# Constant rows, weight loads and a stage border moved between the first layernorm and the projection of a two-layer transformer kernel

## The edit

GpSimd sets the rows of QP to zero after meeting 1, during the layernorm, and then issues the loads of WV and the first three WA once the first four x tiles are normalized; when all 16 are, it sets all 32 rows of each half of KP to -1 (before, ScalarE set one row to -1 and 31 to zero). The queries' other rows are zero there. Meeting 2 between layernorm and projection is gone, and every later meeting has a number one lower; in its place TensorE waits for the last copied tile of the layernorm and VectorE for the last transpose. ScalarE's square writes its unused output to LNJ, so that the grid TG can be made among the constants. ScalarE empties V tiles 0 to 7 before the first sine and 8 to 15 before the second. The rest of the renumbering is cut.

```diff
@@ -1,6 +1,7 @@
 import dataclasses as _dc
 from collections import namedtuple
 from contextlib import ExitStack
+import struct
 import numpy as np
 import concourse.bass as bass
 import concourse.mybir as mybir
@@ -98,12 +99,15 @@
     g.iota(k.CIX, pattern=[[1, 128]], base=0, channel_multiplier=0,
            allow_small_or_imprecise_dtypes=True)
     g.drain().then_inc(s.iota, 1)
-
-
-def act_zero_rows(k, dst, a, n):
-    zero = k.ZCOL[a:a + 32, :].unsqueeze(2).broadcast_to((32, 4, T // 2))
-    for b in range(0, n, 4):
-        k.se.activation(dst[a:a + 32, b:b + 4, :].bitcast(F32), zero, AF.Copy, bias=0.0)
+    g.iota(k.TG, pattern=[[1, T]], base=0, channel_multiplier=0,
+           allow_small_or_imprecise_dtypes=True).then_inc(k.s_prj.grid, 1)
+
+
+def pool_rows(k, dst, value):
+    for a in (32, 96):
+        for b in range(0, dst.shape[1], 4):
+            rows = k.ge.memset(dst[a:a + 32, b:b + 4, :].bitcast(F32), value)
+    return rows
 
 
 def act_consts(k):
@@ -111,8 +115,6 @@
     k.se.wait_ge(s.seed, 1)
     k.se.activation(k.ln4, k.ln4, AF.Ln)
     k.se.activation(k.pi4, k.pi4, AF.Arctan).then_inc(s.act, 1)
-    for a in (32, 96):
-        act_zero_rows(k, k.QP, a, 16)
     k.se.wait_ge(s.lamd, 16)
     k.se.activation(k.LAMB[:], k.LAMB[:], AF.Sigmoid).then_inc(s.act, 1)
 
@@ -229,7 +231,7 @@
     for j in range(4 * g, 4 * g + 4):
         if j >= 2:
             e.wait_ge(s.sq, NT * l + j - 1)
-        e.activation(k.qA[:, (j % 2) * D:(j % 2) * D + D], k.XT[l][j], AF.Square,
+        e.activation(k.LNJ[:, j % 2, :], k.XT[l][j], AF.Square,
                      accum_out=k.ssq[:, j:j + 1]).then_inc(s.sq, 1)
 
 
@@ -465,29 +467,49 @@
 
 
 
+MINUS_ONES = struct.unpack("<f", struct.pack("<I", 0xBF80BF80))[0]
+
+
+def pool_ln(k, s, p):
+    pool_rows(k, k.QP[:], 0.0).then_inc(p.zr, 1)
+    k.ge.wait_ge(s.xn, 4)
+    k.ge.dma_start(out=k.WV, in_=k.h["wv0"][:, :, :]).then_inc(p.wv, 16)
+    for n in range(3):
+        pool_wa(k, p, n)
+    k.ge.wait_ge(s.xn, NT)
+    pool_rows(k, k.KP[:], MINUS_ONES)
+
+
+def pool_wa(k, s, n):
+    k.ge.dma_start(out=k.WA[:, n % 3, :, :], in_=k.h["wqk"][n]).then_inc(s.wa[n % 3], 16)
+
+
 def pool_proj(k, s):
-    g = k.ge
-    g.dma_start(out=k.WV, in_=k.h["wv0"][:, :, :]).then_inc(s.wv, 16)
-    for n in range(10):
-        if n >= 3:
-            g.wait_ge(s.pj, 4 * (n - 2))
-        g.dma_start(out=k.WA[:, n % 3, :, :], in_=k.h["wqk"][n]).then_inc(s.wa[n % 3], 16)
-        if n == 2:
-            g.iota(k.TG, pattern=[[1, T]], base=0, channel_multiplier=0,
-                   allow_small_or_imprecise_dtypes=True).then_inc(s.grid, 1)
+    for n in range(3, 10):
+        k.ge.wait_ge(s.pj, 4 * (n - 2))
+        pool_wa(k, s, n)
 
 
 def act_tables0(k, s):
     e = k.se
-    for a in (32, 96):
-        act_zero_rows(k, k.KP, a, 4)
-        e.drain()
-        e.activation(k.KP[a:a + 1, :, :], k.ZCOL[a:a + 1, :].unsqueeze(2).broadcast_to((1, 4, T)), AF.Copy, bias=-1.0)
     e.wait_ge(s.arg, 1)
     e.activation(k.invc, k.invc, AF.Exp).then_inc(s.sin, 1)
-    for i in range(2):
-        e.wait_ge(s.arg, i + 2)
-        e.activation(k.KQ, k.KQ, AF.Sin).then_inc(s.sin, 1)
+    act_v0(k, s, 0, 8)
+    act_sin0(k, s, 0)
+    act_v0(k, s, 8, NT)
+    act_sin0(k, s, 1)
+
+
+def act_sin0(k, s, i):
+    k.se.wait_ge(s.arg, i + 2)
+    k.se.activation(k.KQ, k.KQ, AF.Sin).then_inc(s.sin, 1)
+
+
+def act_v0(k, s, a, b):
+    for j in range(a, b):
+        k.se.wait_ge(s.pv, j + 1)
+        k.se.activation(k.V0[:, j, :, 0:64], k.psA[:, 2 + j % 2, 0:256].rearrange("p (a d) -> p a d", a=4),
+                        AF.Copy, bias=0.0).then_inc(s.ve, 1)
 
 
 def dve_tables0(k, s):
@@ -537,6 +559,7 @@
 def pe_proj(k, s):
     t = k.te
     t.wait_ge(s.wv, 16)
+    t.wait_ge(k.s_ln.cp, NT)
     for j in range(NT):
         if j >= 2:
             t.wait_ge(s.ve, j - 1)
@@ -575,10 +598,6 @@
 def act_proj(k, s):
     e = k.se
     act_tables0(k, s)
-    for j in range(NT):
-        e.wait_ge(s.pv, j + 1)
-        e.activation(k.V0[:, j, :, 0:64], k.psA[:, 2 + j % 2, 0:256].rearrange("p (a d) -> p a d", a=4),
-                     AF.Copy, bias=0.0).then_inc(s.ve, 1)
     for a in range(40):
         sc = 1.0 if a < 8 else 32.0 ** -0.5
         e.wait_ge(s.pj, a + 1)
@@ -593,6 +612,7 @@
 
 def dve_proj(k, s):
     v = k.ve
+    v.wait_ge(k.s_ln.tp, NT)
     v.memset(k.V0[:, :, :, 64:65], 1.0)
     dve_tables0(k, s)
     for a in range(40):
@@ -618,6 +638,7 @@
     for n in range(10):
         sy.wait_ge(s.rp, 4 * n + 4)
         if n >= 2:
+            sy.wait_ge(s.zr, 1)
             sy.wait_ge(s.bt, 4 * n - 4)
         done = s.qd[n % 2]
         for e in range(2):
@@ -1865,24 +1886,23 @@
     t = k.te
     k.meet(t, 1)
     pe_ln(k, k.s_ln, 0)
+    pe_proj(k, k.s_prj)
     k.meet(t, 2)
-    pe_proj(k, k.s_prj)
-    k.meet(t, 3)
     pe_attn(k, k.s_att)
     pe_wo(k, k.s_wo)
+    k.meet(t, 3)
+    pe_ffn(k, k.s_ffn)
...
@@ -1944,9 +1962,9 @@
     g = k.ge
     pool_consts(k)
     k.meet(g, 1)
+    pool_ln(k, k.s_ln, k.s_prj)
+    pool_proj(k, k.s_prj)
     k.meet(g, 2)
-    pool_proj(k, k.s_prj)
-    k.meet(g, 3)
     pool_attn(k, k.s_att, k.q)
     g.wait_ge(k.s_att.pv, len(steps0()))
     g.wait_ge(k.s_att.y, 64)
...
@@ -2074,13 +2091,14 @@
     k.QP = ar.bf(16, T)
     XT0 = [ar.th[:, o:o + 2 * D].bitcast(F32) for o in
            [63488 + 2 * D * j for j in range(11)] + [8 * T + 2 * D * j for j in range(5)]]
+    k.LNJ = ar.th[:, 26624:30720].bitcast(F32).rearrange("p (a b) -> p a b", a=2)
     k.WA, k.WV = ar.bf(3, 8, 128), ar.bf(8, 256)
     k.COSA, k.SINA = ar.bf(T), ar.bf(T)
     k.ST, k.BT = ar.bf(2, T), ar.bf(2, T)
     k.T1a, k.QS, k.SQ0 = ar.bf(2, 512), ar.bf(2, 512), ar.bf(2, 512)
     k.invc, k.KMX, k.KMT = ar.f32(1), ar.f32(4), ar.f32(4, 4)
     k.XNT4 = k.qBb[:, 0:4 * D].rearrange("p (a b) -> p a b", a=4)
-    k.TG, k.ARG, k.KQ = k.qA[:, 0:T], k.qB[:, 0:T], k.qC[:, 0:T]
+    k.TG, k.ARG, k.KQ = k.qA[:, 768:768 + T], k.qB[:, 0:T], k.qC[:, 0:T]
     k.T2a = k.qA[:, 0:1024].rearrange("p (a b) -> p a b", a=2)
     k.LT = k.qB[:, 0:1024].rearrange("p (a b) -> p a b", a=2)
     XTOP = ARENA_N - 8 * (T + XO)
```

More of the change, by code:

```diff
@@ L1867, in pe_program @@
     pe_ln(k, k.s_ln, 0)
+    pe_proj(k, k.s_prj)
     k.meet(t, 2)
-    pe_proj(k, k.s_prj)
-    k.meet(t, 3)
     pe_attn(k, k.s_att)
     pe_wo(k, k.s_wo)
+    k.meet(t, 3)
+    pe_ffn(k, k.s_ffn)
     k.meet(t, 4)
-    pe_ffn(k, k.s_ffn)
+    pe_lin(k, k.s_lin)
     k.meet(t, 5)
-    pe_lin(k, k.s_lin)
-    k.meet(t, 6)
     for l in range(2):
         pe_qkv1(k, k.s_qkv1, k.s_wt, l)
+        k.meet(t, 6 + 3 * l)
+        pe_loc(k, k.s_loc, l)
         k.meet(t, 7 + 3 * l)
-        pe_loc(k, k.s_loc, l)
-        k.meet(t, 8 + 3 * l)
         pe_mlp(k, k.s_mlp, k.s_wt, l)
         if l == 0:
-            k.meet(t, 9)
+            k.meet(t, 8)
     for j in range(12, 16):
@@ L1894, in act_program @@
     act_ln(k, k.s_ln, 0, k.FM0)
+    act_proj(k, k.s_prj)
     k.meet(e, 2)
-    act_proj(k, k.s_prj)
-    k.meet(e, 3)
     act_attn(k, k.s_att)
     act_wo(k)
+    k.meet(e, 3)
+    act_ffn(k, k.s_ffn)
     k.meet(e, 4)
-    act_ffn(k, k.s_ffn)
+    act_lin(k, k.s_lin, k.s_con1)
     k.meet(e, 5)
-    act_lin(k, k.s_lin, k.s_con1)
-    k.meet(e, 6)
     for l in range(2):
         act_qkv1(k, k.s_qkv1, l)
+        k.meet(e, 6 + 3 * l)
+        act_loc(k, k.s_loc, l)
         k.meet(e, 7 + 3 * l)
-        act_loc(k, k.s_loc, l)
-        k.meet(e, 8 + 3 * l)
         act_mlp(k, k.s_mlp, l)
         if l == 0:
-            k.meet(e, 9)
+            k.meet(e, 8)
 def dve_program(k):
@@ L1919, in dve_program @@
     dve_ln(k, k.s_ln, 0)
+    dve_proj(k, k.s_prj)
     k.meet(v, 2)
-    dve_proj(k, k.s_prj)
-    k.meet(v, 3)
     dve_attn(k, k.s_att)
     dve_wo(k, k.s_wo)
+    k.meet(v, 3)
+    dve_ffn(k, k.s_ffn)
     k.meet(v, 4)
-    dve_ffn(k, k.s_ffn)
+    dve_lin(k, k.s_lin, k.s_con1)
     k.meet(v, 5)
-    dve_lin(k, k.s_lin, k.s_con1)
-    k.meet(v, 6)
     for l in range(2):
@@ L1932, in dve_program @@
         dve_bound1(k, k.s_loc, l)
+        k.meet(v, 6 + 3 * l)
+        dve_loc(k, k.s_loc, l)
         k.meet(v, 7 + 3 * l)
-        dve_loc(k, k.s_loc, l)
-        k.meet(v, 8 + 3 * l)
         dve_mlp(k, k.s_mlp, l)
         if l == 0:
-            k.meet(v, 9)
+            k.meet(v, 8)
     for j in range(12, 16):
@@ L1956, in pool_program @@
     pool_ffn_load(k, k.s_ffn, 0)
+    k.meet(g, 3)
+    pool_ffn(k, k.s_ffn)
     k.meet(g, 4)
-    pool_ffn(k, k.s_ffn)
-    k.meet(g, 5)
     pool_lin(k, k.s_lin)
     pool_con1(k, k.s_con1)
-    k.meet(g, 6)
+    k.meet(g, 5)
     pool_w2(k, k.s_wt, 0, slice(0, 16))
     for l in range(2):
+        k.meet(g, 6 + 3 * l)
         k.meet(g, 7 + 3 * l)
-        k.meet(g, 8 + 3 * l)
         pool_mlp(k, k.s_wt, k.s_mlp, l)
         if l == 0:
-            k.meet(g, 9)
+            k.meet(g, 8)
 def sp_program(k):
@@ L1976, in sp_program @@
     k.meet(sy, 1)
+    sp_proj(k, k.s_prj)
     k.meet(sy, 2)
```

(14 more changed lines are left out.)

## What the kernel has to compute

```python
xn = _layernorm(x, axis=-1)
x = x + _L0_attn_ref(xn, ...) + _L0_ffn_ref(xn, ...)      # layer 0
...                                                       # layer 1
# in _L0_attn_ref: 16 query heads, 4 key/value heads, head size 64 in two halves of 32
q = (x @ Wq.T).reshape(B, T, H, HEAD_DIM).transpose(0, 2, 1, 3)
kv = (x @ Wkv.T).reshape(B, T, 2, KH, HEAD_DIM).transpose(2, 0, 3, 1, 4)
k, v = (kv[0], kv[1])
q1, q2 = (q[..., :HALF_DIM], q[..., HALF_DIM:])
k1, k2 = (k[..., :HALF_DIM], k[..., HALF_DIM:])
q1 = _apply_rope(q1, cos, sin)                            # and q2, k1, k2
s1 = jnp.einsum('bhqd,bhkd->bhqk', q1, k1) * scale        # and s2 from q2, k2
a1 = _softmax(causal(s1)); a2 = _softmax(causal(s2))
y = (a1 - lam * a2) @ v
```

## Baseline

| what | value |
|---|---|
| TensorE busy | 2673.3 us, 82% of the span |
| VectorE busy | 1640.4 us, 51% |
| ScalarE busy | 1497.8 us, 46% |
| GpSimd busy | 360.8 us, 11% |
| mean granted TensorE clock | 0.905 on the slowest core |
| granted clock by stretch | 1.00 to 80 us, 0.50 from 80 to 120, 0.80 from 120 to 140, 1.00 from 140 to 200 |
| first V matmul starts | at 85.84 us, after waiting 10.56 us, which the load of WV ended |

### Profiler output for the unedited kernel

The page is one execution under the profiler, slowest core; times in us unless marked ns, Lnnn a source line. Parts: engine busy times, 40 slices in busy tenths (PEclk is TensorE's granted clock), DMA queues, the critical chain, the costliest instruction groups (busy, mean ns, idle before and its releaser), DMA issues.

```text
span 3241.9 us, 47586 instructions; the slowest of 8 cores (3212.9 to 3241.9 us)
## 1 busy us (share of the span) xinstructions
PE 2673.3 (82%) x17203; PEld 1323.8 (41%) x17384; DVE 1640.4 (51%) x1928; ACT 1497.8 (46%) x1888; POOL 360.8 (11%) x256
## 2 busy tenths in 40 slices
PE   1488777777765889998698886999996987999999
PEld 1234444444432344444243442444442452444444
DVE  4475898888973666766344534211212725221223
ACT  8487899999940212222145865110202884210210
POOL 0000213223221121221100000000000000000000
PEclk9798887787887999999899998999998988999999
DMA  3131335866676656664643012421442011440434
GB/s 105 29 77 40 85 87 125 160 141 154 157 196 213 162 175 142 148 190 66 142 76 54 10 19 52 75 49 33 78 72 53 1 27 18 82 78 7 76 87 157
DMA packets 327282, 299.68 MB, mean 92 GB/s; under 512 B 261904, under 2 KB 270352, under 8 KB 321936
## 3 DMA queue, kind: packets, MB, share of 16 engines
q1 hardware_dynamic: 288736, 176.02, 22.6%
q0 software_dynamic: 38320, 120.60, 18.3%
HBM read 277.56 MB, written 42.47 MB: 99 GB/s over the span
## 4 chain that ended last, share of the span: by engine, by line
PE 62%; ACT 15%; issue 6%; DVE 5%; DMA 4%; DVEq 2%; POOLq 1%; POOL 1%; SPq 1%; ACTq 1%
PE psA L1661 18%; PE psB L1682 9%; ACT ARENA L719 7%; PE psB L1012 4%; PE psA L662 3%; PE psA L1028 3%; PE psA L1427 3%; PE psA L1031 3%; DMA ARENA<-wquT_s 3%; ACT ARENA L1575 3%; PE psB L679 2%; PE psB L1230 2%; PE psA L1628 2%; PE psA L1440 2%; PE psA L554 2%
## 5 line engine op out<-in xcount | busy, mean ns | idle before, releaser
L1661 PE MATMUL psA<-QBUF,ARENA 128*128 128x512 bf16 x2758 | 611.0, 381 | 23.0 <-DVE ARENA L1798 19.9
L719 ACT ACTIVATE ARENA<-psA 128x1024 bf16<-128x1024 f32 (+3 forms) x640 | 545.1, 901 | 64.9 <-PE psA L666 35.9
L1661 PEld LDWEIGHTS psA<-QBUF,ARENA 128*128 128x128 bf16 x2816 | 276.9, 98 | 357.3 <-issue 29.0
L1750 ACT ACTIVATE ARENA<-psA,B1GC 128x512 bf16<-128x512 f32 x176 | 120.7, 687 | 634.6 <-PE psA L1661 634.5
L662 PE MATMUL psA<-ARENA 64*128 64x512 bf16 (+3 forms) x1280 | 273.5, 418 | 158.6 <-ACT ARENA L719 145.3
L1798 DVE SCALAR_TENSOR_TENSOR ARENA<-psA,B1AC,ARENA 128x512 bf16<-128x512 f32 x176 | 131.9, 750 | 495.0 <-ACT ARENA L1750 495.0
L1682 PE MATMUL psB<-ARENA 128*128 128x512 bf16 x1382 | 304.8, 379 | 1.4
L679 PE MATMUL psB<-ARENA 128*128 128x65 bf16 x4352 | 282.1, 212 | 1.4 <-DVE ARENA L746 1.2
L679 PEld LDWEIGHTS psB<-ARENA 128*128 128x128 bf16 x4352 | 213.2, 109 | 118.6 <-issue 118.6
L1028 PE MATMUL psA<-ARENA 128*128 128x512 bf16 (+1 forms) x750 | 176.7, 378 | 74.9 <-DMA ARENA<-wquT_s 44.3
L418 POOL TENSOR_TENSOR ARENA<-ARENA,QBUF 128x2048 bf16<-128x2048 bf16 (+1 forms) x42 | 151.5, 3607 | 639.6 <-DVE ARENA L391 639.6
(11 more groups left out here) (285 smaller groups left out, 3666.0 us busy)
## 6 DMA issues: line engine op xcount, KB each, us to landing
ARENA<-w POOLq DMA_DIRECT2D x88, 512.0 KB, 5.1
ARENA<-wqgT_s POOLq DMA_DIRECT2D x20, 1024.0 KB, 5.8
ARENA<-wquT_s POOLq DMA_DIRECT2D x20, 1024.0 KB, 9.2
ARENA<-x_in SPq DMA_DIRECT2D x32, 512.0 KB, 6.7
x_s<-ARENA SPq DMA_DIRECT2D x32, 512.0 KB, 3.7
ARENA<-x_s SPq DMA_DIRECT2D x32, 512.0 KB, 4.9
QBUF<-wg SPq DMA_DIRECT2D x22, 512.0 KB, 4.6
QBUF<-wu SPq DMA_DIRECT2D x22, 512.0 KB, 4.5
```

The lines of the kernel that those rows point to most:

```text
L719: e.activation(k.U0[:, i % 4, :, off:512], k.psA[:, b:b + 2, off:512], AF.Exp).then_inc(s.ex, 1)
L1661: mm = t.matmul(k.psA[:, 2 * (st % 2) + ag, :], k.W1S[:, n % 4, ag, ic, :], k.XH[:, ic, c:c + 512], start=(ic == 0), stop=(ic == 7))
```

## Forecast, written ahead of the run

Where the change acts, ScalarE was taken to bound the kernel, not TensorE. Terms of 14.4 and 35 us, together 50 at best, less 7 for waits and clock, took 3247 to about 3204 us, 8 times in 10 between 3188 and 3224.

## Timing with the edit

The kernel now needs 1.3% less time.

The changed kernel takes 0.9872 of the time before (95% interval 0.9838 to 0.9906); the median time is 3208.41 us (3201.43 to 3209.12), 38.9 us under the 3247.3 of before. In some executions the cores of one half of the chip show a lower granted clock and end later, so all times and ratios in this document are of the other executions, and the rows after the change, whose profiled execution had this on cores 4 to 7, are read from core 0 (span 3198.7 us, mean granted clock 0.908).

A forecast was written before the change was run, and what follows sets the result against it.

The forecast's parts named there:

- Less work and another order ahead of the tables: From the layernorm's end to the first key tile: 61.4 us becomes about 26, 35 us less.
- The sum: Whole kernel: 50 us gained at best, 7 us taken back, from 3247 to about 3204 us.
- VectorE's waits for GpSimd's fills: In layernorm and tables: passes may wait for a fill; 5 to 10 us taken off together with a slower clock.
- The layernorm was said to start when SyncE has issued the last load of x: At meeting 1: without ScalarE's zeros it falls to SyncE at 19.0 us instead of 33.4.
- The rest of the earlier start: In the layernorm: all of it moves by the 14.4 us won at meeting 1, to an end near 64 us.
- A slower clock in the V tiles: In the V tiles: a slower clock, within the 5 to 10 us taken off together with VectorE's waits.
- The weights were to be there in time: Ahead of the V tiles: GpSimd's eight fills end near 50 us, WV lands about 7 us after issue, before 64.
- The feared turn to no gain: At GpSimd's fills: about 12 us each, WV issued near 115 us, V starting at 123 as before; time 3250 us.
- Nothing was to change later: From the 40 key and query tiles on: all stages stay as they are.

## Looking back

### Why the prediction was right, and which of its terms were not

**The main cause.** The gain was made behind the layernorm and not ahead of it. Before, ScalarE wrote the constant rows of KP for 21.4 us ahead of the cosine and sine tables, and emptied the V tiles only after the tables. With the rows of KP alone put back on ScalarE the first key tile came 19.2 us later behind the layernorm's end and the kernel took 0.9923 of the time before instead of 0.9872; with the V tiles alone put back behind both sines it came 16.2 us later and the kernel took 0.9922. The two make 35.4 us, and the stretch from the layernorm's end to the first key tile went from 61.6 us to 26.1. The measured gain of the whole change is 41.6 us by the ratio, 38.9 by the medians.

**Less work and another order ahead of the tables were said to bring 35 us: right.** The sum put the stretch at 26 us, with VectorE's waits for GpSimd's fills priced apart; it is 26.1 with such a wait inside. Where the first table pass met no fill, with the rows of KP put back on ScalarE and with the meeting put back, the time from its start to the first key tile was 2.4 us shorter (23.5 and 23.4 us against 25.9). So without the wait the stretch would be about 23.7 us, an estimate, and this term 37.9 us: about 3 us more than forecast.

**The layernorm was said to start when SyncE has issued the last load of x, 14.4 us earlier: right in mechanism, and in size for the core it was read from.** On core 4, whose row of before gave the sum its 19.0 us, the layernorm starts 14.8 us earlier. That core's issues of x took the longest of the eight, 15.50 us before against 11.7 to 13.5 on the others. While ScalarE was last at the meeting, at 33.4 us on every core, this difference was hidden; now the eight cores start at 15.4 to 19.3 us, 17.1 us earlier on average and 18.7 on core 0.

**VectorE's waits for GpSimd's fills were put at 5 to 10 us, with 7 in the sum: the step that failed.** They cost 14.1 us in the layernorm and 2.4 behind it (the table pass itself got 3.0 us longer), 16.5 in all. GpSimd took 3.7 us for a fill (29.46 / 8), near the estimate of 3.8; the allowance of 5 to 10 us did not count how often VectorE would wait for a whole one. Four passes in a row, 2.98 us when alone, took 15.58 us, 3.9 us each: behind each pass GpSimd's next fill went first. Another 2.1 us went to a pass of 128 x 4 elements that met a fill and took 2.25 us instead of 0.17. Here are VectorE's 16 passes, core 0, in the groups by line, before and after (busy time and mean ns behind the bar):

```profile
L275 DVE TENSOR_SCALAR QBUF<-ARENA,stats 128x1024 bf16<-128x1024 f32 x16 | 11.8, 808 | 0.0
```

```profile
L109 POOL MEMSET ARENA<- 32x4096 f32 x10 | 36.4, 3674 | 32.7 <-DVE QBUF L277 21.4 <-SPq L85 11.2
...
L277 DVE TENSOR_SCALAR QBUF<-ARENA,stats 128x1024 bf16<-128x1024 f32 x16 | 24.4, 1594 | 0.0
```

The wait shows as a busy engine: VectorE's busy time for the same work doubled, and no idle time appears in front of it (0.0). With the fills of QP moved behind the tables the four passes took 2.98 us and the layernorm 43.8 instead of 57.9. With the same bytes in fills a quarter as long the first group's four passes took 5.33 us, the next group's 5.27 and the layernorm 48.3, so the length of one fill sets the price.

The Trainium skill, SBUF — State Buffer, section "Who interferes with whom", says that VectorE in a two-port mode and GpSimd contend for a shared pair of ports, which whoever issues first holds for the whole instruction, and the other is blocked. The traces agree: 3.9 us a pass beside fills of 3.7, 1.3 beside fills of 1.0.

**The rest of the earlier start was to be kept: wrong, and the time came out near by luck.** Of 14.8 to 18.7 us won ahead of the layernorm the fills took back 14.1 in it. With the zeros of QP alone put back on ScalarE the layernorm started at 34.17 us, lasted 43.8, and the kernel took 0.9873 of the time before, which the measurement cannot tell from 0.9872; attention started some 4 us later. The forecast of 3204 us lies 4.4 us under the 3208.41 measured because errors of opposite sign nearly cancelled. On core 0 the earlier start brought 18.7 us and not 14.4, the stretch behind the layernorm 37.9 and not 35, the projection 0.5 and not 0, and the fills cost 16.5 and not 7: 40.6 us in place of 42.4 (14.4 + 35 - 7; the sum had rounded the first two to 50).

**A slower clock in the V tiles was in the same allowance: it cost nothing that the trace shows.** TensorE's granted clock was 0.74 from 60 to 80 us, but on core 0 ScalarE had emptied the first eight V tiles at 82.7 us and then waited 1.80 us for VectorE before the first sine, and it had emptied the last at 95.7 and waited 1.84 us before the second.

**The weights were to be there in time: right.** WV was issued at 46.0 us and the V tiles waited for the layernorm's last copy, at 73.45, not for a load. The feared turn to no gain, fills of 12 us because GpSimd gets its turn between VectorE's passes, did not come. The two did take turns, but that cost GpSimd little: its eight fills took 29.46 us, where eight fills behind the tables took 27.9.

**A meeting as such was given no term: nearly right.** Put back with the fills and loads ahead of it, it made the first key tile 2.4 us later, while VectorE waited 7.80 us there for GpSimd's fills of KP. What a meeting costs with no fills ahead of it was not tried.

**Nothing was to change later: right.** The projection's 40 tiles took 104.5 us before and 104.0 after.

### What to carry to other kernels

Work moved to an idle GpSimd is not free when VectorE runs fast passes beside it: count VectorE's passes that fall into the fills and charge each nearly the length of one fill (3.2 us beside fills of 3.7 here, 0.6 beside fills of 1.0), then cut the fills short or move them beside other work (beside the key and query tiles the same eight fills cost nothing that the trace shows, and attention started 13.6 us earlier than in the changed kernel). When an engine that was last at a meeting gets faster, read the next arrival from all cores: here it differed by 3.9 us between them, and one core's row priced the term right for that core alone. And look for work that one engine does for two others in sequence: giving V tiles their place between the two sines was worth 16.2 us without taking away a single instruction.

### What the runs showed of the hardware that was not expected

- VectorE's row sums were not held up: four took 4.60 us beside the fills, as before. Its table pass and its smallest scalar pass were: 128 x 4 elements took 2.25 us instead of 0.17. The Trainium skill, SBUF — State Buffer, section "Who interferes with whom", says that a reduction never contends on this chip and that such scalar passes can; the trace agrees on both.
- A wait for the other engine's instruction is shown as busy time of the waiting engine (24.4 us instead of 11.8 for the same 16 passes), so the busy share of VectorE does not tell that it stood still.
- ScalarE takes 7.03 us to write one partition of 8192 elements, and 3.61 us for 32 partitions of 4096 words. Setting all 32 rows to -1 took GpSimd one fill of 3.5 us, and did without the row apart.
- Issuing 16 loads of x took SyncE 11.7 us on one core and 15.5 on another of the same run. Why they differ was not tried.
- The granted clock of TensorE on core 0 was 0.74 from 60 to 80 us, 0.91 from 80 to 100 and 1.00 from 100 to 180; before, on the same core, it was 0.81 from 60 to 80 and 0.50 from 80 to 120, where TensorE was busy for 3.57 us.
